# Output stages: the second normalisation's variance by token in rows, its reciprocal spread over the channels by a product with ones

## The diff under test

The squares are now the stationary operand: for each of the 4 groups of 128 tokens one product with a single column of `average` gives the variance with tokens in partitions, 128 x 4 values in all. ACT takes the root of these and DVE the reciprocal of these. DVE then multiplies the identity by them into `spread` (128 x 512), and PE multiplies by ones, which writes the reciprocal into all 96 partitions of `ps_v`. ACT makes a scaled copy `cT` of `ps_c` (centred values times the weight), and DVE multiplies `ps_v` by `cT`. The order of the steps on DVE and PE changes with it.

```diff
@@ -1446,7 +1446,8 @@
         gate, x = sb("gate_in", [HALF, 2, OTILE], HELD), sb("x_in", [128, OSUB, C], HELD)
         parts, stats = sb("parts", [128, OSUB, 6], 2), sb("stats", [128, OSUB, 2], 2)
         yT = sb("yT", [HALF, 2, OTILE], 2)
-        x2T, sqT, stdT, xnT = sb("x2T", [C, OTILE], 3), sb("sqT", [C, OTILE], 2), sb("stdT", [C, OTILE], 2), sb("xnT_o", [C, OTILE], 2)
+        x2T, sqT, cT, xnT = sb("x2T", [C, OTILE], 3), sb("sqT", [C, OTILE], 2), sb("cT", [C, OTILE], 2), sb("xnT_o", [C, OTILE], 2)
+        inverse, spread = sb("inverse", [128, OSUB], 2), sb("spread", [128, OSUB, 128], 2)
         hT, x3T = sb("hT", [128, HPARTS, OTILE], 2), sb("x3T", [C, OTILE], 2)
         rows = sb("rows_o", [128, OSUB, C], 3)
         parts_f, stats_f = sb("parts_f", [128, OSUB, 6], 1)[0], sb("stats_f", [128, OSUB, 2], 2)
@@ -1553,15 +1554,23 @@
                     t = normed
                     dve.wait_ge(s.o_std, first + t + 1)
                     if t >= 2:
-                        dve.wait_ge(s.o_h, HPARTS * (first + t - 1))
-                    link(dve.reciprocal(stdT[t % 2][:, :], stdT[t % 2][:, :]))
-                    stt(xnT[t % 2][:, :], ps_c[0:C, :], w["norm2_w"][:, 0:1], stdT[t % 2][:, :], ALU.mult, ALU.mult).then_inc(s.o_xn, 1)
+                        dve.wait_ge(s.o_replicated, first + t - 1)
+                    link(dve.reciprocal(inverse[t % 2][:, :], inverse[t % 2][:, :]))
+                    tt(spread[t % 2][:, :, :], s.ident[:, :].unsqueeze(1).to_broadcast([128, OSUB, 128]),
+                       inverse[t % 2][:, :].unsqueeze(2).to_broadcast([128, OSUB, 128]), ALU.mult).then_inc(s.o_spread, 1)
                 if added is not None:
                     t = added
                     dve.wait_ge(s.o_o, first + t + 1)
                     if t >= 2:
                         dve.wait_ge(s.o_back, first + t - 1)
                     stt(x3T[t % 2][:, :], ps_b[0:C, :], w["fc2_b"][:, 0:1], x2T[t % 3][:, :], ALU.add, ALU.add).then_inc(s.o_x3, 1)
+                if normed is not None:
+                    t = normed
+                    dve.wait_ge(s.o_replicated, first + t + 1)
+                    if t >= 2:
+                        dve.wait_ge(s.o_h, HPARTS * (first + t - 1))
+                    dve.wait_ge(s.o_centred, first + t + 1)
+                    tt(xnT[t % 2][:, :], ps_v[0:C, :], cT[t % 2][:, :], ALU.mult).then_inc(s.o_xn, 1)
                 if final and ended is not None:
                     t = ended
                     dve.wait_ge(s.o_std_f, t + 1)
@@ -1607,6 +1616,9 @@
                     if t >= 2:
                         act.wait_ge(s.o_v, first + t - 1)
                     act.activation(sqT[t % 2][:, :], ps_c[0:C, :], ACT.Square).then_inc(s.o_sq, 1)
+                    if t >= 2:
+                        act.wait_ge(s.o_xn, first + t - 1)
+                    act.activation(cT[t % 2][:, :], ps_c[0:C, :], ACT.Identity, scale=w["norm2_w"][:, 0:1]).then_inc(s.o_centred, 1)
                 if inner is not None:
                     gelu(inner, 2)
                 if back is not None:
@@ -1634,7 +1646,7 @@
                     act.wait_ge(s.o_v, first + t + 1)
                     if t >= 2:
                         act.wait_ge(s.o_xn, first + t - 1)
-                    act.activation(stdT[t % 2][:, :], ps_v[0:C, :], ACT.Sqrt, bias=eps[0:C, 0:1]).then_inc(s.o_std, 1)
+                    act.activation(inverse[t % 2][:, :], ps_v[:, 0:OSUB], ACT.Sqrt, bias=eps[:, 0:1]).then_inc(s.o_std, 1)
 
         @block.tensor
         def _(pe):
@@ -1653,6 +1665,10 @@
                             last = pe.transpose(ps_y[h][0:HALF, j * 128:(j + 1) * 128], y[t % HELD][:, j, h * HALF:(h + 1) * HALF],
                                                 s.ident[:, :])
                     last.then_inc(s.o_flipped, 1)
+                if inner is not None:
+                    pe.wait_ge(s.o_spread, first + inner + 1)
+                    pe.matmul(ps_v[0:C, :], s.ones[:, 0:C], spread[inner % 2][:, :, :].rearrange("p j q -> p (j q)"),
+                              start=True, stop=True).then_inc(s.o_replicated, 1)
                 if owed is not None:
                     t = owed
                     if t >= 1:
@@ -1692,7 +1708,7 @@
                     t = owed
                     pe.wait_ge(s.o_x2T, first + t + 1)
                     if t >= 1:
-                        pe.wait_ge(s.o_xn, first + t)
+                        pe.wait_ge(s.o_centred, first + t)
                     pe.matmul(ps_c[0:C, :], centre[:, :], x2T[t % 3][:, :], start=True, stop=True).then_inc(s.o_c, 1)
                 if inner is not None:
                     widened(inner, 2)
@@ -1702,8 +1718,10 @@
                     t = owed
                     pe.wait_ge(s.o_sq, first + t + 1)
                     if t >= 1:
-                        pe.wait_ge(s.o_std, first + t)
-                    pe.matmul(ps_v[0:C, :], average[:, :], sqT[t % 2][:, :], start=True, stop=True).then_inc(s.o_v, 1)
+                        pe.wait_ge(s.o_xn, first + t)
+                    for j in range(OSUB):
+                        last = pe.matmul(ps_v[:, j:j + 1], sqT[t % 2][:, j * 128:(j + 1) * 128], average[:, 0:1], start=True, stop=True)
+                    last.then_inc(s.o_v, 1)
                 if inner is not None:
                     narrowed(inner, 2).then_inc(s.o_o, 1)
 
@@ -2431,6 +2449,9 @@
         self.o_sq = sem("o_sq")
         self.o_v = sem("o_v")
         self.o_std = sem("o_std")
+        self.o_spread = sem("o_spread")
+        self.o_replicated = sem("o_replicated")
+        self.o_centred = sem("o_centred")
         self.o_xn = sem("o_xn")
         self.o_h = sem("o_h")
         self.o_gelu = sem("o_gelu")
```

## What the kernel has to compute

```python
def _ln(x, w, b):
    mu = jnp.mean(x, -1, keepdims=True)
    var = jnp.mean((x - mu) ** 2, -1, keepdims=True)
    return (x - mu) * jax.lax.rsqrt(var + EPS) * w + b

def _layer(x, p, tree):
    ...
    y = (Cs * Hh + p['Ds'] * u).reshape(Bn, HH, WW, D_IN)
    y = _ln(y, p['out_norm_w'], p['out_norm_b']) * jax.nn.silu(z)
    x = x + y @ p['out_proj_w'].T
    h = _ln(x, p['norm2_w'], p['norm2_b'])
    h = jax.nn.gelu(h @ p['fc1_w'].T + p['fc1_b'], approximate=False)
    return x + h @ p['fc2_w'].T + p['fc2_b']
```

## The kernel as it stood

| | |
|---|---|
| time, median of 3 executions | 10107.71 us (10085.02 to 10110.64) |
| the profiled execution's own time | 10086.55 us |
| its span | 10084.7 us |
| PE / DVE / ACT busy, share of the span | 62% / 64% / 36% |
| `RECIPROCAL` of 96 x 512 at L1557 | 98 times, from 3909.2 to 9150.5 us |
| window 8900 to 9150 us, in the second output stage | DVE busy 236.71, PE 185.48, ACT 143.78 of 250 us, PE clock 1.00 |
| first output stage: two successive tiles' first `ps_y` products start | 4209.85 and 4223.50 us, so 13.65 us a tile |

### Profiler output for the unedited kernel

How to read it: one execution, slowest core, us unless ns; L and a number is a source line. 1 busy time by engine, 2 the same in 40 slices (tenths; PEclk the granted TensorE clock), 3 DMA queues, 4 the chain that set the end, 5 groups by cost and what they waited for, 6 DMA issues and landing times. The chain is left out here.

```text
span 10084.7 us, 94535 instructions
## 1 busy us (share of the span) xinstructions
PE 6243.1 (62%) x23268; PEld 3723.0 (37%) x23268; DVE 6405.4 (64%) x11785; ACT 3637.8 (36%) x6466; POOL 3302.6 (33%) x3279
## 2 busy tenths in 40 slices
PE   0299996424444556881299996424444556776999
PEld 0144444313333333330144444313333333335776
DVE  4788993425555667885888972425555667997333
ACT  1121225633333334662121225634343334555211
POOL 0000004667777772000000004667777771001000
PEclk9999996555555557995699996555555558997999
DMA  4111115657776554332111115757776553333552
GB/s 128 58 42 39 45 43 169 231 137 211 216 211 145 145 128 111 117 104 54 59 46 34 45 44 178 231 133 214 217 214 141 144 127 106 104 103 95 112 109 62
DMA packets 799043, 1223.22 MB, mean 121 GB/s; under 512 B 293892, under 2 KB 640237, under 8 KB 783569
## 3 DMA queue, kind: packets, MB, share of 16 engines
q1 hardware_dynamic: 601324, 813.07, 27.1%
q0 software_dynamic: 162240, 366.93, 15.2%
q10 hardware_dynamic: 35253, 40.60, 1.5%
HBM read 693.69 MB, written 584.29 MB: 127 GB/s over the span
## 5 line engine op out<-in xcount | busy, mean ns | idle before, releaser
L619 PE MATMUL ps_c<-padded,taps 96*96 96x392 f32 x4608 | 1585.0, 503 | 29.1 <-ACT gate L660 29.1
L619 PEld LDWEIGHTS ps_c<-padded,taps 96*96 96x96 f32 x4608 | 755.1, 166 | 858.9 <-issue 756.5
L854 POOL MEMSET padding<- 128x2304 int32 x2 | 4.0, 2023 | 2416.5 <-POOLq L708 2416.5
L1059 PE MATMUL ps_coef_up<-ident,coef_up 128*96 128x128 f32 x1152 | 313.1, 427 | 669.3 <-ACT coef_up L1229 613.7
L1161 POOL DMA_INDIRECT mid_wf<-rows_up,rec_up x576 | 583.4, 1013 | 318.2 <-DVE rows_up L1199 170.8
L669 ACT ACTIVATE uT<-ps_c,w_conv_b 96x392 f32<-96x392 f32 x256 | 135.5, 578 | 1520.5 <-PE ps_c L619 1520.5
L1153 POOL DMA_INDIRECT wf_up<-mid_wf,rec_up x576 | 599.1, 1040 | 231.6 <-issue 153.6
L1300 POOL DMA_INDIRECT parents_down<-mid_hidden,rec_down x576 | 609.0, 1057 | 180.1 <-issue 128.4
L1309 POOL DMA_INDIRECT mid_hidden<-rows_down,rec_down x576 | 599.6, 1041 | 194.4 <-issue 166.8
L1059 PE MATMUL ps_base_down<-ident,base_down 128*96 128x128 f32 x1152 | 313.6, 427 | 552.3 <-DVE base_down L1355 552.3
L1193 DVE TENSOR_TENSOR_SCAN scanT_up<-coefT_up,scanT_up,ps_base_up 96x256 f32<-96x256 f32 x576 | 397.7, 730 | 359.5 <-PE ps_base_up L1059 338.8
(11 more groups left out here) (509 smaller groups left out, 15502.5 us busy)
## 6 DMA issues: line engine op xcount, KB each, us to landing
mid_wf<-wf_w_w SPq DMA_DIRECT2D x98, 1536.0 KB, 6.1
mid_sorted<-sorted_up SPq DMA_DIRECT2D x288, 384.0 KB
sorted_down<-mid_sorted SPq DMA_DIRECT2D x288, 384.0 KB
bands_gp<-mid_band_rows SPq DMA_DIRECT2D x48, 840.0 KB, 6.8
mid_gate<-gate ACTq DMA_DIRECT2D x128, 294.0 KB, 2.6
mid_uT<-uT SPq DMA_DIRECT2D x128, 294.0 KB
uT_w_w<-mid_uT SPq DMA_DIRECT2D x98, 384.0 KB
mid_nat<-nat_w_w SPq DMA_DIRECT2D x98, 384.0 KB, 7.1
```

Source lines behind the costliest of these rows:

```text
L619: last = pe.matmul(f["ps_c"][slot][0:HALF, h, 0:TILE], s.taps[:, h * TAPS + tap, :], f["padded"][:, h, m * TROWS + tap // 3:m * TROWS + ta ...
L1059: last = pe.transpose(bank[0:HALF, h, j * 128:(j + 1) * 128], src[:, j, h * HALF:(h + 1) * HALF], s.ident[:, :])
```

## Timing with the edit

New time over old: 0.9912, so faster.

| | before | after |
|---|---|---|
| time, median of 3 | 10107.71 us (10085.02 to 10110.64) | 10007.68 us (10005.11 to 10023.82) |
| ratio, 95% interval | | 0.9912 (0.9885 to 0.9939) |
| profiled execution: time, span | 10086.55, 10084.7 us | 10023.82, 10022.0 us |
| first output stage: start of the first to start of the last `ps_y` product | 651.4 us | 650.5 us |
| second output stage, the same | 722.3 us | 648.7 us |

The account below looks back on a forecast made before the run. A ring was taken to bound the first output stage, DVE alone the second. With the ring at 14.0 us in either, 17 us lost and 64 gained net 47, taken as 42: 10107.7 - 42 = 10066 us, between 10020 and 10112.

Parts of the forecast that it names:

- the sum behind the forecast: Both output stages: the first loses 49 x 0.35 = 17 us, the second gains 49 x 1.3 = 64 us; net 47 us.
- the ring: Both output stages: y, transposes, out_proj, ACT's copy and table load, gelus, narrowing products, y again; some 14.0 us after the change.
- nearly full beside it: First layer's output stage, 13.65 us a tile: DVE was taken as almost fully busy, but not as what sets the tile.
- product with ones: PE, between the transposes and out_proj: a product of 512 columns, 0.86 us, mostly swallowed by the first gelu's wait.
- slack before the first gelu: ACT's first gelu waited 0.82 us for PE, which was to swallow most of the 0.86 us product.
- scaled copy, net of small waits: ACT, ahead of the last gelu and the narrowing products: 0.6 us, of which 0.35 us should stay.
- DVE's own round: Second output stage: DVE sheds about 2.4 us a tile, waits perhaps 0.6 us for the replicated row; about 13.8 us.
- the spread: DVE's added step in each tile, estimated at 0.7 us after an operation of like size.
- the four one-column products: PE's variance products of one column in each tile: claimed to cost about what the wide one did.
- The rival: One-column products cost PE twice, replication idles PE, some 1.5 us more a tile; about 10205 us, chance of slower 0.10.

## Afterwards

### Why the prediction was wrong

The prediction was 10066 us in a range from 10020 to 10112; the time was 10007.68 us. The direction was right, the size (42 us) less than half of the 100 us between the medians. The traces put 85 us into the two output stages, where the sum behind the forecast had 47.

**The main cause of the gain was foreseen.** It is DVE's reciprocal of 96 x 512 values, 3.35 us a tile, in the second layer's output stage, where DVE was busy without a gap and PE waited 2.6 us for it. With 0.87 us in its place (0.18 for the reciprocal of 128 x 4 values, 0.69 for spreading it over the identity) a tile went from 15.32 to 13.35 us, and that stage from 722.3 to 648.7 us, 73.6 us less. The forecast for it was 64 us. Two runs show that it is the reciprocal: with it taken of only 4 of the 512 columns in the kernel before and nothing else changed, the second stage fell to 12.30 us a tile; put back on DVE in the kernel after, beside the path, it rose by the full 3.3 us and more (16.8 us in its first full tile, about 18.3 in most).

**The step that failed: "so the ring takes some 14.0 us in either stage".** The ring is the chain of steps, each waiting for the one before, that leads from a tile's y back to the next tile's y. I had the first stage's tile go from 13.65 to 14.0 us, on the argument that its ring runs over PE and ACT with DVE "nearly full beside it", so that the change only adds to it. It went to 13.34. The reciprocal was itself in that ring: it held back the normalised values (`xnT`) and, behind them in DVE's program order, the MLP's sum (`x3T`), and PE waited 1.27 us a tile for that sum before it could go on to the MLP's next products. With the reciprocal made small alone, the first stage's tile fell by 1.48 us, from 13.65 to 12.17. The terms then close:

| first stage, us a tile | forecast | measured | shown by |
|---|---|---|---|
| reciprocal off the ring | 0 | -1.48 | reciprocal made small: 12.17 |
| product with ones | about 0 (0.86 less 0.82 of slack before the first gelu) | +0.86 | product issued twice: 14.20, 0.86 more than after |
| scaled copy, net of small waits | +0.35 | +0.30 | copy moved out: 13.04, 0.30 less than after |
| sum | +0.35 | -0.32 | 13.34 less 13.65: -0.31 |

The 0.86 us is what a second such product adds; that the first one costs the same is inferred from the sum, which closes to 0.01 us.

The 0.82 us of slack before the first gelu, which I let swallow the product, went away with the wait for `x3T`: with the reciprocal made small the first gelu starts when its table is loaded, with no wait. So the product is paid in full. The two errors are one: a gap was taken as given that the change itself closes.

The same 14.0 us stood for the second stage. A tile took 13.35 us there, so its ring can't be longer than that, and the stage gained more than the 64 us forecast.

**DVE's own round in the second stage.** I gave it 13.8 us; it took 13.35 us, as the run with the scaled copy moved later on ACT shows, where the first stage went to 13.04 and this one stayed. The figures that the prediction names, 15.31 less 2.4 and plus 0.6 of wait, make 13.5 and not 13.8. The measured durations give 13.4: 3.35 us off, 0.18 and 0.69 on, 0.06 off the last multiplication (0.75 to 0.69), 0.6 of wait. The 13.8 did not enter the forecast, which took the ring's 14.0.

**Durations and distances.** Instructions of one engine that don't wait start before the last has ended in the records: a copy, a gelu and the copy of the rows on ACT, 0.68, 0.69 and 0.50 us long, started 0.57 us apart. A sum of durations is too long by about 0.1 us for each such step. The Trainium skill (ScalarE: Activation LUTs, What ACT_TABLE_LOAD costs) puts the overlap of back-to-back activations at about 93 ns; the trace agrees with 0.11 us.

**A term that nobody had.** In 13 of the steady tiles after (7 in the first stage, 6 in the second) the granted clock of PE fell to half for 3.4 us and the tile took 1.69 us longer, 22 us in all; before there was none. It hid most of the gain of the first stage: 651.4 to 650.5 us. With the scaled copy moved, the drops were gone and the kernel took 9965.11 us. Why the clock fell in these tiles stays open.

**Right in their sizes:** the spread (0.7 forecast, 0.69 measured), the product with ones (0.86; half of the 1.88 us that the prediction read it from would be 0.94), the four one-column products (0.81 us for the wide one's 0.86). The rival, that these cost twice as much and the replication leaves PE idle, did not come: PE went from transposes to replication without a gap.

**What lies outside the tiles.** 74.5 us of the gain lie between the first and the last tile of the two stages, and 10.7 us in their draining, for which the forecast had no term; with the reciprocal made small the draining was 18 us shorter than before. The rest of the 100 us is no effect of the change that these runs show: the kernel before had a median of 10107.71 us in its three executions and 10098.55 in 13 more, which leaves 91 against the 85 of the traces.

### What to carry to other kernels

Before an idle gap is used to swallow a new cost, ask what makes the gap: if it is the wait for the very thing that the change takes away, gap and cost don't cancel. Follow the slow instruction in program order too; whatever stands behind it on its engine is late with it, here `x3T`, and its readers are in the ring. In a chain without waits, take distances from start to start, not sums of durations.

### What the runs showed of the hardware

The reciprocal costs by the column: 174 ns for 96 x 4 and 3348 ns for 96 x 512 make 6.25 ns a column, against 1.02 ns for a product of two tensors (0.56 us for 384 columns, 0.95 for 768). The Trainium skill (VectorE: DVE Perf Modes, First, the fixed hardware budget) says that it is an iterative divide with a repeat count of 8. These rows show what a column costs, 6.1 times as much as in the product, and not the repeats.

PE's clock after the change, from the busy time by stretch around one slow tile (PE clock behind the five engines):

```profile
4202.80:4216.10 13.30, 11.75 (x49) 6.13 (x49) 9.44 (x24) 8.39 (x14) 0.54 (x1) 1.00 0.38 115
4216.30:4219.70 3.40, 3.40 (x8) 1.39 (x6) 1.43 (x5) 1.23 (x2) 0.43 (x1) 0.50 0.25 79
4219.70:4229.40 9.70, 9.70 (x42) 5.16 (x42) 7.72 (x16) 5.38 (x9) 0.00 (x0) 1.00 0.26 93
```

0.50 and 1.00 are 1.2 and 2.4 GHz. The Trainium skill (TensorE: Matmul & The Clock Gate, What's actually happening) gives the clock gate these two levels. The granted clock in this trace agrees, with 0.50 and 1.00. PE had been busy 11.75 of the 13.3 us before the fall, more than the 11.13 of 13.65 us of a tile before the change, where the clock never fell. Its one wait in a tile was that for ACT's rows, 1.55 us here. The first stages of all six kernels sort by this wait: 1.55 us in the three that had drops (the kernel after, that with the wide reciprocal put back, that with the doubled product), 1.25 us in the three that had none (the kernel before, that with the small reciprocal, that with the copy moved). The second stages of the six sort the same way, 1.55 us with drops and 1.25 without. PE's longest wait does not sort them: the second stage of the kernel before waited 1.7 us a tile for y besides, and the clock never fell there. Nor does its busy time: with the copy moved PE was busy 361.28 of 400 us in the first stage, the most of the six, and there was no drop. That the wait for the rows and the drops go together is shown; that this wait is the cause is not, nor why the clock falls in one tile and not in the next. With the scaled copy where the change has it, the wait is 1.55 us and the drops are there; moved, it is 1.25 and they are gone.
